# FP4 feed-forward stages: the clamp and the addition of the rounding on GpSimd instead of VectorE

## The chip, the cores and the metric

The kernel runs on one core of a Trainium2 chip. The core has TensorE (matrix products, 128x128), VectorE (DVE in the rows), ScalarE (ACT), GpSimd (POOL) and SyncE (SP, which here issues DMAs only). They run their own instruction streams and meet at semaphores. The metric is the device time of one execution in microseconds; lower is better.

## The reference, cut to what matters

The program is a chain of blocks on an activation x of 4 x 1024 rows of 256 numbers: an FP4 feed-forward, a local attention over 32 rows, the FP4 feed-forward again, an expert feed-forward, a causal attention, and the expert feed-forward again. Only the two FP4 feed-forwards are touched. Each computes

```
x = x + 0.5 * ffn(layernorm(x))
def fp4_quant_dequant(x):            # blocks of 16 along the last axis
    scale = max(max(abs(xb)) / 6, 1e-12)
    xn = xb / scale
    q = GRID[searchsorted(MID, abs(xn))] * sign(xn) * scale   # 0 .5 1 1.5 2 3 4 6
def ffn(x):
    gate = fp4(x) @ fp4(w_gate).T ; y = fp4(x) @ fp4(w_up).T    # 256 -> 704
    h = silu(gate) * y
    return fp4(h) @ fp4(w_down).T                                # 704 -> 256
```

So two things are quantised in the running loop: the normalised x, and the gated product h. Rounding to the FP4 grid is done without a table: the float's exponent bits, with one bit of the mantissa set, give a number ("magic") proportional to the spacing of the grid at that place; it is clamped below at 1.5 and multiplied by 2**22; adding it to the value and subtracting it again rounds the value to that spacing.

## The kernel before, in words

The 4096 rows lie as 32 tiles of 128 rows; four tiles make a group (8 groups a stage). x stays in SBUF for the whole program. There is no planner: each engine has its own instruction stream, written out by hand in `fp4_ffn` as a function `step(n, g, s, end)` for tile n, and semaphores order the engines against each other. The functions of one step:

- TensorE, step n: transposes the quantised h of tile n (L555), computes gate and up for tile n+2 (L535, eight matmuls each), then the down product of tile n (L569). In the second step of a group (j = 1) it also transposes the next group's x (L524), one half ahead of the down product and one behind it. The gate matmuls of tile n+2 wait until the product h of tile n+1 has been read out of PSUM (semaphore `h_ok`); the transposes wait for `h_quant` of tile n.
- ScalarE, step n: copies the transposed h, computes silu of tile n+2, in some steps copies transposed x or normalises a group.
- VectorE, step n: at j = 0 first rounds the next group's normalised x (`x_rounding`, four instructions of 128x1024: L177, L180, L182, L189); at j = 2 takes statistics of x two groups ahead (`x_stats`); at j = 3 computes block scales of that x (`x_scales`). Then `make_h(n + 2)`: the product silu x up (L437), block maxima (L150), scale (L152), reciprocal (L154), division (L168), and the first part of the rounding, `fp4_round_up`: exponent bits (L177), clamp and scale (L180), addition (L182). Last it adds the down product of tile n to x (L472).
- GpSimd, step n: at j = 0 rescales the rounded x (`x_rescale`), at j = 2 computes 1/sqrt of the variance, at j = 3 divides x by its scales (`x_divide`); then `h_finish(n + 2)`: the subtraction (L496) and the multiplication with the block scales (L163), after which the tile counts as quantised (`h_quant`).

h has four buffers, magic (`hmagic`) two. So tile n+2 is made while TensorE works on step n and is used in step n+2. No DMA is issued in the stages' loops. The two calls are `fp4_ffn(ch, "f0_", True)` and `fp4_ffn(ch, "f1_", False)`; in the rows the tiles of both are named f_h, f_hmagic, f_hs, f_xn and so on.

Of the kernel before, what the change touches and what calls it, by code (L numbers as in the profile page):

```python
# [17 lines left out]
U32 = mybir.dt.uint32  # L18
I32 = mybir.dt.int32
ALU = mybir.AluOpType  # L20
# [15 lines left out]
XB, HB = GT * D // BLK, FF4 // BLK  # L36
# [7 lines left out]
RND = float(2 ** 22)  # L44
TIE = 1.0 - 2.0 ** -23
EXP_BITS, HALF_BIT = 0x7F800000, 0x00400000
# [11 lines left out]
def blocks(ap):  # L58
    return ap.rearrange("p (b k) -> p b k", k=BLK)


def by_block(small, nb):
    return small[:, 0:nb].unsqueeze(2).broadcast_to([P, nb, BLK])


class Chip:
# [39 lines left out]
    def sem(self, name):  # L106

        if name not in self.sems:
            self.sems[name] = self.ctx.enter_context(self.nc.semaphore(name))
        return self.sems[name]  # L110
# [12 lines left out]
def group_stats(ch, dve, g):  # L123

    nc = ch.nc
    for j in range(GT):
        nc.vector.bn_stats(ch.st6[:, j, :], ch.tile(g * GT + j))
    nc.vector.drain()
    for j in range(GT):
        nc.vector.bn_aggr(ch.mv[:, j, :], ch.st6[:, j, :])  # L130
    nc.vector.drain()
    return nc.vector.tensor_scalar(ch.veps[:, :], ch.mv[:, :, 1], EPS, None, ALU.add)
# [15 lines left out]
def fp4_scale(nc, src, nb, amax, sc, rinv, tie=True):  # L148

    nc.vector.tensor_reduce(amax[:, 0:nb], blocks(src), AX_X, ALU.max, apply_absolute_value=True)  # L150
    nc.vector.drain()
    nc.vector.tensor_scalar(sc[:, 0:nb], amax[:, 0:nb], 1.0 / 6.0, 1e-12, ALU.mult, ALU.max)  # L152
    nc.vector.drain()
    last = nc.vector.reciprocal(rinv[:, 0:nb], sc[:, 0:nb])  # L154
    if not tie:
        return last
    nc.vector.drain()
    return nc.vector.tensor_scalar(rinv[:, 0:nb], rinv[:, 0:nb], TIE, None, ALU.mult)
# [7 lines left out]
def fp4_divide(nc, a, nb, rinv):  # L166

    return nc.vector.scalar_tensor_tensor(out=blocks(a), in0=blocks(a), scalar=TIE, in1=by_block(rinv, nb),  # L168
                                          op0=ALU.mult, op1=ALU.mult)


def fp4_round_up(nc, a, magic):

    nc.vector.tensor_scalar(magic.bitcast(U32), a.bitcast(U32), EXP_BITS, HALF_BIT,  # L177
                            ALU.bitwise_and, ALU.bitwise_or)
    nc.vector.drain()
    nc.vector.tensor_scalar(magic, magic, 1.5, RND, ALU.max, ALU.mult)  # L180
    nc.vector.drain()
    return nc.vector.tensor_tensor(a, a, magic, ALU.add)  # L182


def fp4_round(nc, a, magic):

    fp4_round_up(nc, a, magic)
    nc.vector.drain()
    return nc.vector.tensor_tensor(a, a, magic, ALU.subtract)  # L189


def prepare(ch, x, w_gate, w_up, w_down, a):
# [174 lines left out]
def fp4_ffn(ch, name, first):  # L367
# [6 lines left out]
    nc, ps = ch.nc, ch.ps  # L374
# [3 lines left out]
    with ExitStack() as ctx:  # L378
# [5 lines left out]
        h = ch.sb(name + "h", [P, 4, FF4], ctx=ctx)  # L384
        hmagic = ch.sb(name + "hmagic", [P, 2, FF4], ctx=ctx)
        hs = ch.sb(name + "hs", [P, 4, 3, HB], ctx=ctx)
        hT = ch.sb(name + "hT", [P, FC, P], ctx=ctx)
        sem = lambda s: ch.sem("fp4_" + s)
# [3 lines left out]
        stats, rstd_ok, x_scaled, x_div, x_round, x_quant = map(  # L392
            sem, ("stats", "rstd", "x_scaled", "x_div", "x_round", "x_quant"))
        x_turned, x_stored = sem("x_turned"), sem("x_stored")
        gate_ok, up_ok, silu_ok, h_ok, h_round, h_quant = map(
            sem, ("gate", "up", "silu", "h", "h_round", "h_quant"))
        h_turned, h_stored, down_ok, x_added = map(sem, ("h_turned", "h_stored", "down", "x_added"))
        xn_flat = xn[:, :, :].rearrange("p t d -> p (t d)")
        block = ctx.enter_context(nc.Block())
# [1 line left out]
        def turns(eng, body):  # L401

            with eng.Fori(0, TURNS - 1) as i:
                for s in range(STEPS):
                    body(i * STEPS + s, i * 2 + s // GT, s, False)
            for s in range(STEPS):
                body((TURNS - 1) * STEPS + s, (TURNS - 1) * 2 + s // GT, s, s >= GT)

        def exists(n, k):

            return not isinstance(n, int) or n + k < TILES

        def has(g, k):

            return not isinstance(g, int) or g + k < GROUPS

        @block.vector
        def _(dve):
            def x_stats(g):
                dve.sem_inc(ch.fence, 1)  # L420
                group_stats(ch, dve, g)
                nc.vector.tensor_scalar(nmean[:, :], ch.mv[:, :, 0], -1.0, None, ALU.mult).then_inc(stats, 1)

            def x_scales(g):

                dve.wait_ge(xn_ok, g + 1)
                fp4_scale(nc, xn_flat, XB, xs[:, 0, :], xs[:, 1, :], xs[:, 2, :]).then_inc(x_scaled, 1)

            def x_rounding(g):
                dve.wait_ge(x_div, g + 1)  # L430
                fp4_round(nc, xn_flat, xmagic[:, :]).then_inc(x_round, 1)

            def make_h(n, buf, first_two=False):

                dve.wait_ge(up_ok, n + 1)
                dve.wait_ge(silu_ok, n + 1)
                nc.vector.tensor_tensor(h[:, buf, :].rearrange("p (b n) -> p b n", b=2),  # L437
                                        sg[:, :].rearrange("p (b n) -> p b n", b=2),
                                        ps[:, UP:UP + 2, 0:FH], ALU.mult).then_inc(h_ok, 1)
                nc.vector.drain()  # L440
                s = hs[:, buf, :, :]
                fp4_scale(nc, h[:, buf, :], HB, s[:, 0, :], s[:, 1, :], s[:, 2, :], tie=False)
                nc.vector.drain()
                if not first_two:
                    dve.wait_ge(h_quant, n - 1)
                fp4_divide(nc, h[:, buf, :], HB, s[:, 2, :])
                nc.vector.drain()
                fp4_round_up(nc, h[:, buf, :], hmagic[:, buf % 2, :]).then_inc(h_round, 1)

            if first:  # L450
                dve.wait_ge(ch.loaded_x, 16 * BATCHES)
            x_stats(0)
            x_scales(0)
            x_rounding(0)
            dve.sem_inc(h_turned, 1)
            x_stats(1)
            make_h(0, 0, True)
            x_scales(1)
            make_h(1, 1, True)

            def step(n, g, s, end):
                j = s % GT
                if j == 0 and has(g, 1):
                    x_rounding(g + 1)
                if j == 2 and has(g, 2):
                    x_stats(g + 2)
                if j == 3 and has(g, 2):
                    x_scales(g + 2)
                if exists(n, 2):
                    make_h(n + 2, (s + 2) % 4)  # L470
                dve.wait_ge(down_ok, n + 1)
                nc.vector.scalar_tensor_tensor(out=ch.tile(n), in0=ps[:, DOWN, 0:D], scalar=0.5,  # L472
                                               in1=ch.tile(n), op0=ALU.mult, op1=ALU.add
                                               ).then_inc(x_added, 1)
            turns(dve, step)

        @block.gpsimd
        def _(pool):
            def rstd(g):
                pool.wait_ge(stats, g + 1)  # L480
                group_rstd(ch)
                nc.gpsimd.drain()
                nc.gpsimd.tensor_tensor(shift[:, :], nmean[:, :], ch.rstd[:, :], ALU.mult).then_inc(rstd_ok, 1)

            def x_divide(g):
                pool.wait_ge(x_scaled, g + 1)
                fp4_times(nc.gpsimd, xn_flat, XB, xs[:, 2, :]).then_inc(x_div, 1)

            def x_rescale(g):
                pool.wait_ge(x_round, g + 1)  # L490
                fp4_times(nc.gpsimd, xn_flat, XB, xs[:, 1, :]).then_inc(x_quant, 1)

            def h_finish(n, buf):

                pool.wait_ge(h_round, n + 1)
                nc.gpsimd.tensor_tensor(h[:, buf, :], h[:, buf, :], hmagic[:, buf % 2, :], ALU.subtract)  # L496
                nc.gpsimd.drain()
                fp4_times(nc.gpsimd, h[:, buf, :], HB, hs[:, buf, 1, :]).then_inc(h_quant, 1)

            rstd(0)  # L500
            x_divide(0)
            x_rescale(0)
            rstd(1)
            h_finish(0, 0)
            x_divide(1)
            h_finish(1, 1)

            def step(n, g, s, end):
                j = s % GT
                if j == 0 and has(g, 1):  # L510
                    x_rescale(g + 1)
                if j == 2 and has(g, 2):
                    rstd(g + 2)
                if j == 3 and has(g, 2):
                    x_divide(g + 2)
                if exists(n, 2):
                    h_finish(n + 2, (s + 2) % 4)
            turns(pool, step)
# [1563 lines left out]
```

## Time and profile before

| what | us |
|---|---|
| median of 3 runs | 2724.09 (2723.9 to 2727.89) |
| the profiled execution's own time | 2724.74 |
| its span, first to last instruction | 2722.9 |
| first FP4 stage, about | 80 to 390 of the span |
| second FP4 stage, about | 590 to 920 of the span |

A profile row names a line, an engine, an operation and the tiles it writes and reads, with times in us. "Span" is from the first to the last instruction of the profiled execution. A bracket at the end of a row gives the idle time of the engine ahead of the instruction and what ended it.

### The profile page before, as it was taken

The page shows a single profiled execution, that of the slowest core. Times are in us where ns is not written, and L with a number is a line of the kernel's source. Part 1 is how long each engine was busy: PE and PEld are TensorE (multiplying, and loading weights), DVE is VectorE, ACT ScalarE, POOL GpSimd, SP SyncE. Part 2 cuts the span into 40 slices and gives each one's busy share as a digit, 9 for nine tenths or more (in the row PEclk, how much of TensorE's full clock was granted, in tenths as well). Part 3 has the DMA queues.
Part 4 walks back from the last instruction along what each step waited for, and adds up shares of the span by engine and source line. Part 5 has one row for each costly group of instructions (what it writes and reads, how often), then busy time and mean ns, then how long its engine had stood idle before and what let it go on. Part 6 is the DMA issues. An engine that isn't in the chain of part 4 may idle for free. (4 is left out here: it accounts for less than half of the span.)

```text
span 2722.9 us, 42612 instructions
## 1 busy us (share of the span) xinstructions
PE 2155.3 (79%) x11491; PEld 1393.5 (51%) x11492; DVE 1867.6 (69%) x3754; ACT 897.4 (33%) x1736; POOL 879.3 (32%) x880
## 2 busy tenths in 40 slices
PE   1699986668999748889868588888888966588885
PEld 1466655335666646667656233333333355466664
DVE  5689866028998675667978566667666447666687
ACT  1222212012222222333337154555455523233332
POOL 1344431004444465556325200000000026555551
PEclk9999995559999758999979599999999985699998
DMA  4000000200000232223325522313322005122234
GB/s 151 1 0 0 0 1 0 37 9 1 0 0 0 89 130 70 79 77 93 114 63 147 76 35 38 48 25 47 48 33 40 1 13 186 57 77 79 79 111 143
DMA packets 105536, 149.76 MB, mean 55 GB/s; under 512 B 19110, under 2 KB 75724, under 8 KB 104908
## 3 DMA queue, kind: packets, MB, share of 16 engines
q1 hardware_dynamic: 85696, 98.14, 15.9%
q0 software_dynamic: 17472, 48.80, 5.6%
q8 instruction: 71, 1.16, 0.2%
q10 hardware_dynamic: 2252, 1.29, 0.2%
q14 instruction: 45, 0.37, 0.0%
HBM read 100.71 MB, written 47.20 MB: 54 GB/s over the span
## 5 line engine op out<-in xcount | busy, mean ns | idle before, releaser
L1798 DVE TENSOR_REDUCE t_nm<-ps 128x1 f32<-128x512 f32 (+3 forms) x768 | 396.5, 553 | 176.3 <-PE ps L1880 116.2
L1860 ACT ACTIVATE t_E<-ps 128x1024 f32<-128x1024 f32 (+3 forms) x384 | 306.0, 810 | 286.6 <-PE ps L1904 189.8
L1328 PE MATMUL ps<-m_w,m_xT 128*128 (+1 forms) x1248 | 349.0, 415 | 0.1
L1877 PE MATMUL ps<-t_Ks,t_Qs 96*128 96x512 bf16 (+3 forms) x768 | 249.1, 351 | 83.4 <-DVE t_nm L1798 38.1
L1328 PEld LDWEIGHTS ps<-m_w,m_xT 128*128 128x128 f32 x1248 | 223.7, 190 | 55.4 <-issue 4.8
L1877 PEld LDWEIGHTS ps<-t_Ks,t_Qs 96*128 96x128 bf16 x768 | 73.2, 98 | 314.6 <-DVE t_nm L1798 262.9
L535 PE MATMUL ps<-wgT,f_xT 128*128 128x352 f32 x512 | 180.3, 499 | 38.3 <-DVE f_h L437 36.2
L1901 PE MATMUL ps<-t_Qs,t_Ks 98*128 98x512 bf16 (+3 forms) x768 | 206.3, 335 | 5.0 <-DMA t_Qs<-t_mT 3.4
L1784 POOL COPY t_Va<-t_V 128x128 f32 (+1 forms) x64 | 16.2, 299 | 591.7 <-DVE t_mp L1809 591.2
L1348 PE MATMUL ps<-m_w,m_hT 128*128 (+1 forms) x1248 | 203.2, 299 | 0.7 <-DVE m_hT L1427 0.7
L496 POOL TENSOR_TENSOR f_h<-f_h,f_hmagic 128x704 f32<-128x704 f32 x64 | 108.2, 1690 | 288.8 <-DVE f_h L182 288.8
L569 PE MATMUL ps<-wdT,f_hT 128*128 128x256 f32 (+1 forms) x768 | 193.0, 394 | 7.4 <-DVE X L472 5.4
L1279 POOL DMA_INDIRECT m_picked_out<-m_y,m_dst_row x144 | 142.8, 991 | 145.9 <-DVE m_y L1443 139.2
L1415 DVE TENSOR_TENSOR m_ab<-ps,m_b 128x512 f32<-128x512 f32 x208 | 143.2, 689 | 63.6 <-issue 52.8
L1379 ACT ACTIVATE m_ab<-m_ab 128x256 f32<-128x256 f32 x208 | 86.9, 418 | 265.5 <-DVE m_ab L1415 187.6
L569 PEld LDWEIGHTS ps<-wdT,f_hT 128*128 128x128 f32 (+1 forms) x768 | 140.8, 191 | 54.5 <-issue 27.7
L1348 PEld LDWEIGHTS ps<-m_w,m_hT 128*128 128x128 f32 x1248 | 164.1, 192 | 4.7 <-DVE m_hT L1427 0.9
L1918 PE MATMUL ps<-t_E,t_Va 128*32 128x512 f32 (+3 forms) x1536 | 163.2, 499 | 0.0
L535 PE MATMUL ps<-wuT,f_xT 128*128 128x352 f32 x512 | 162.9, 461 | 0.0
L1269 POOL DMA_INDIRECT m_xg<-m_rows,m_src_row x144 | 140.8, 978 | 59.1 <-issue 44.4
L535 PEld LDWEIGHTS ps<-wgT,f_xT 128*128 128x128 f32 x512 | 99.4, 204 | 94.8 <-issue 50.0
L1386 ACT ACTIVATE m_hT<-ps 128x256 fp32r<-128x256 f32 x208 | 80.1, 385 | 199.5 <-PE ps L1338 117.3
(277 smaller groups left out, 4031.6 us busy)
## 6 DMA issues: line engine op xcount, KB each, us to landing
m_yl<-m_picked_out SPq DMA_DIRECT2D x64, 256.0 KB, 2.8
m_raw<-in_L_ffn_rw SPq DMA_DIRECT2D x48, 256.0 KB, 3.2
t_parts<-t_qkv_part SPq DMA_DIRECT2D x64, 192.0 KB, 2.8
t_Qs<-t_parts SPq DMA_DIRECT2D x96, 128.0 KB, 4.4
t_Ks<-t_parts SPq DMA_DIRECT2D x96, 128.0 KB, 6.6
m_rows<-m_xn SPq DMA_DIRECT2D x16, 512.0 KB, 4.2
m_xg<-m_rows POOLq DMA_DIRECT2D x64, 128.0 KB
X<-in_L_attn_x SPq DMA_DIRECT2D x4, 1024.0 KB, 12.7
```

What stands on the lines that cost most here:

```text
L535: last = nc.tensor.matmul(ps[:, bank + half, 0:FH], xT[:, par, c, j * P:(j + 1) * P], w[:, c, half * FH:(half + 1) * FH], start=c == 0, st ...
L569: last = nc.tensor.matmul(ps[:, DOWN, 0:D], hT[0:rr, r, :], ch.wdT[0:rr, r, :], start=r == 0, stop=r == FC - 1)
L1269: nc.gpsimd.indirect_dma_start(out=xg[:, i % RING, :], out_offset=None, in_=rows[:, :], in_offset=bass.IndirectOffsetOnAxis(ap=src_row[:, ...
L1279: nc.gpsimd.indirect_dma_start(out=picked_out[:, :], out_offset=bass.IndirectOffsetOnAxis(ap=dst_row[:, i:i + 1], axis=0), in_=y[:, i % RI ...
L1328: last = nc.tensor.matmul(ps[:, H1 + u, :], xT[:, u, kx, k, :], of_expert(w1, kw, e, k), start=n == 0, stop=n == 3 * DC - 1)
L1348: last = nc.tensor.matmul(ps[:, OUT + u, 0:D], hT[:, u, kh, f, :], of_expert(w2, kw, e, f), start=n == 0, stop=n == 3 * FK - 1)
L1415: tt(ab[:, u, :], ps[:, H1 + u, :], row_of(b1, e), ALU.add).then_inc(ab_ok, 1)
L1798: nc.vector.tensor_reduce(dst, ps[:, MAXB + k % 2, 0:n], AX_X, ALU.max, negate=True).then_inc(max_ok, 1)
L1860: nc.scalar.activation(E[:, s % NPB, :, 0:n], ps[:, bank:bank + 2, 0:n], ACT.Exp, scale=float(HD) ** -0.5).then_inc(e_ok, 1)
L1877: last = nc.tensor.matmul(o[:, 0:n], Qs[0:STACK, c, h, qb * P:(qb + 1) * P], Ks[0:STACK, c, h, k0:k0 + n], start=True, stop=not diag)
L1901: last = nc.tensor.matmul(o[:, 0:n], Ks[:, c, h, kb * P:(kb + 1) * P], Qs[:, c, h, q0:q0 + n], start=True, stop=not diag)
L1918: last = nc.tensor.matmul(ps[h * WIN:(h + 1) * WIN, YB, off:512], Va[:, c, kb, h * VW:h * VW + WIN], E[:, (2 * k + h // 2) % NPB, h % 2, 0 ...
```

## The change

`fp4_round_up` is split in two: `fp4_exponent` (exponent bits, on VectorE) and `fp4_snap` (clamp, addition, subtraction, on the engine it is given). For x and for the weights both run on VectorE in the same order as before. For h, VectorE ends with the exponent bits; GpSimd does clamp, addition and subtraction, then the multiplication as before. VectorE's wait for the tile two before (`h_quant`) stands ahead of the exponent bits instead of ahead of the division. GpSimd increments a fence semaphore once in each `h_finish`.

```diff
-def fp4_round_up(nc, a, magic):
-    nc.vector.tensor_scalar(magic.bitcast(U32), a.bitcast(U32), EXP_BITS, HALF_BIT,
-                            ALU.bitwise_and, ALU.bitwise_or)
+def fp4_exponent(nc, a, magic):
+    return nc.vector.tensor_scalar(magic.bitcast(U32), a.bitcast(U32), EXP_BITS, HALF_BIT,
+                                   ALU.bitwise_and, ALU.bitwise_or)
+
+def fp4_snap(eng, a, magic):
+    eng.tensor_scalar(magic, magic, 1.5, RND, ALU.max, ALU.mult)
+    eng.drain()
+    eng.tensor_tensor(a, a, magic, ALU.add)
+    eng.drain()
+    return eng.tensor_tensor(a, a, magic, ALU.subtract)
+
+def fp4_round(nc, a, magic):
+    fp4_exponent(nc, a, magic)
     nc.vector.drain()
-    nc.vector.tensor_scalar(magic, magic, 1.5, RND, ALU.max, ALU.mult)
-    nc.vector.drain()
-    return nc.vector.tensor_tensor(a, a, magic, ALU.add)
-
-def fp4_round(nc, a, magic):
-    fp4_round_up(nc, a, magic)
-    nc.vector.drain()
-    return nc.vector.tensor_tensor(a, a, magic, ALU.subtract)
+    return fp4_snap(nc.vector, a, magic)
...
             def make_h(n, buf, first_two=False):
...
+                fp4_divide(nc, h[:, buf, :], HB, s[:, 2, :])
+                nc.vector.drain()
                 if not first_two:
                     dve.wait_ge(h_quant, n - 1)
-                fp4_divide(nc, h[:, buf, :], HB, s[:, 2, :])
-                nc.vector.drain()
-                fp4_round_up(nc, h[:, buf, :], hmagic[:, buf % 2, :]).then_inc(h_round, 1)
+                fp4_exponent(nc, h[:, buf, :], hmagic[:, buf % 2, :]).then_inc(h_exp, 1)
...
             def h_finish(n, buf):
-                pool.wait_ge(h_round, n + 1)
-                nc.gpsimd.tensor_tensor(h[:, buf, :], h[:, buf, :], hmagic[:, buf % 2, :], ALU.subtract)
+                pool.wait_ge(h_exp, n + 1)
+                pool.sem_inc(ch.fence, 1)
+                fp4_snap(nc.gpsimd, h[:, buf, :], hmagic[:, buf % 2, :])
                 nc.gpsimd.drain()
                 fp4_times(nc.gpsimd, h[:, buf, :], HB, hs[:, buf, 1, :]).then_inc(h_quant, 1)
```

## Rows read from the trace of the kernel before

**Rows 1.** The page's engines: busy us (share of the span) x instructions.
```profile
PE 2155.3 (79%) x11491; PEld 1393.5 (51%) x11492; DVE 1867.6 (69%) x3754; ACT 897.4 (33%) x1736; POOL 879.3 (32%) x880
```

**Rows 2.** Instructions on f_h: xcount, duration ns min/median/max, first and last start us.
```profile
L437 DVE TENSOR_TENSOR f_h<-f_silu,ps x64: 873/879/889, 94.3 to 903.8; 128x704 f32<-128x704 f32 x64
L150 DVE TENSOR_REDUCE f_hs<-f_h x64: 885/886/887, 95.3 to 904.8; 128x44 f32<-128x704 f32 x64
L168 DVE SCALAR_TENSOR_TENSOR f_h<-f_h,f_hs x64: 891/892/895, 97.0 to 906.5; 128x704 f32<-128x704 f32 x64
L177 DVE TENSOR_SCALAR f_hmagic<-f_h x64: 526/527/529, 98.0 to 907.5; 128x704 uint32<-128x704 uint32 x64
L182 DVE TENSOR_TENSOR f_h<-f_h,f_hmagic x64: 891/891/894, 99.2 to 908.7; 128x704 f32<-128x704 f32 x64
L496 POOL TENSOR_TENSOR f_h<-f_h,f_hmagic x64: 1669/1678/2057, 100.1 to 909.7; 128x704 f32<-128x704 f32 x64
L163 POOL TENSOR_TENSOR f_h<-f_h,f_hs x64: 1384/1387/1651, 102.0 to 911.5; 128x704 f32<-128x704 f32 x64
```

**Rows 3.** The same view of f_hs (two rows) and of f_hmagic (one).
```profile
L152 DVE TENSOR_SCALAR f_hs<-f_hs x64: 185/202/1158, 96.2 to 905.8; 128x44 f32<-128x44 f32 x64
L154 DVE RECIPROCAL f_hs<-f_hs x64: 427/428/429, 96.5 to 906.0; 128x44 f32<-128x44 f32 x64
...
L180 DVE TENSOR_SCALAR f_hmagic<-f_hmagic x64: 526/527/529, 98.6 to 908.1; 128x704 f32<-128x704 f32 x64
```

**Rows 4.** Timeline about one x rounding: start us, duration us, engine, line, what.
```profile
744.21 1.67 POOL L496 TENSOR_TENSOR f_h<-f_h,f_hmagic 128x704 f32<-128x704 f32 x1 [3.76 <-DVE f_h L182]
744.38 2.04 DVE L177 TENSOR_SCALAR f_xmagic<-f_xn 128x1024 uint32<-128x1024 uint32 x1
746.02 1.65 POOL L163 TENSOR_TENSOR f_h<-f_h,f_hs 128x704 f32<-128x704 f32 x1
746.50 1.72 DVE L180 TENSOR_SCALAR f_xmagic<-f_xmagic 128x1024 f32<-128x1024 f32 x1
...
750.73 0.88 DVE L437 TENSOR_TENSOR f_h<-f_silu,ps 128x704 f32<-128x704 f32 x1
750.90 1.93 POOL L163 TENSOR_TENSOR f_xn<-f_xn,f_xs 128x1024 f32<-128x1024 f32 x1 [3.23 <-DVE f_xn L189]
...
751.76 2.60 PE L535 MATMUL ps<-wgT,f_xT 128*128 128x352 f32 x8 [2.73 <-DVE f_h L437]
```

**Rows 5.** Timeline: the second stage's first x rounding inside the loop.
```profile
634.18 1.65 POOL L163 TENSOR_TENSOR f_h<-f_h,f_hs 128x704 f32<-128x704 f32 x1
634.66 2.25 DVE L182 TENSOR_TENSOR f_xn<-f_xn,f_xmagic 128x1024 f32<-128x1024 f32 x1
```

**Rows 6.** Timeline of TensorE over two steps without x rounding.
```profile
760.44 0.82 PE L555 MATMUL ps<-ident,f_h 128*128 128x128 f32 x6
...
769.00 0.88 PE L555 MATMUL ps<-ident,f_h 128*128 128x128 f32 x6
...
772.09 2.53 PE L535 MATMUL ps<-wuT,f_xT 128*128 128x352 f32 x8
...
777.33 0.88 PE L555 MATMUL ps<-ident,f_h 128*128 128x128 f32 x6
```

**Rows 7.** Timeline of VectorE: first and last L182 in the loops' x roundings (7 a stage).
```profile
111.84 2.37 DVE L182 TENSOR_TENSOR f_xn<-f_xn,f_xmagic 128x1024 f32<-128x1024 f32 x1
...
344.93 1.22 DVE L182 TENSOR_TENSOR f_xn<-f_xn,f_xmagic 128x1024 f32<-128x1024 f32 x1
...
860.75 1.22 DVE L182 TENSOR_TENSOR f_xn<-f_xn,f_xmagic 128x1024 f32<-128x1024 f32 x1
```

**Rows 8.** GpSimd's only tensor_scalar and a copy of that width, columns as in Rows 2.
```profile
L1283 POOL TENSOR_SCALAR m_half_b<-m_b x2: 874/876/877, 1026.1 to 2349.2; 128x256 f32<-128x256 f32 x2
...
L1993 POOL COPY t_y<-t_V x32: 402/404/597, 2187.8 to 2224.0; 128x256 f32 x32
```

**Rows 9.** Timeline of TensorE in the first stage, behind an x rounding.
```profile
154.07 5.03 PE L535 MATMUL ps<-wgT,f_xT 128*128 128x352 f32 x8 [2.75 <-DVE f_h L437]
```

More of the change, by code:

```diff
@@ L394, in fp4_ffn @@
         x_turned, x_stored = sem("x_turned"), sem("x_stored")
-        gate_ok, up_ok, silu_ok, h_ok, h_round, h_quant = map(
-            sem, ("gate", "up", "silu", "h", "h_round", "h_quant"))
+        gate_ok, up_ok, silu_ok, h_ok, h_exp, h_quant = map(
+            sem, ("gate", "up", "silu", "h", "h_exp", "h_quant"))
         h_turned, h_stored, down_ok, x_added = map(sem, ("h_turned", "h_stored", "down", "x_added"))
```

## The prediction, before the changed kernel had run

> **What bounds the kernel now.** I read the page's table of engines first, then the two FP4 stages (about 80 to 390 us and 600 to 920 us) tile by tile. Over the whole span GpSimd is busy 32% and VectorE 69% [rows 1], which invites moving work from one to the other; but the change touches 64 tiles of two stages, so only those stages count. The next view is the list of instructions on the gated tile [rows 2, 3]: VectorE spends 0.88 + 0.89 + 0.20 + 0.43 + 0.89 + 0.53 + 0.53 + 0.89 us on one, GpSimd 1.68 + 1.39. The timeline [rows 4] shows a stage that two engines bound together. TensorE's step for one tile, start of the transposes to the next start, is 777.33 - 769.00 = 8.33 us, with no idle time in it [rows 6]. Once in four tiles VectorE puts the rounding of the next group's normalised input (four instructions on xn, "the x rounding") ahead of the next tile's product L437, and TensorE then idles 2.73 us for that product [rows 4]. A group of four tiles so takes 37.7 us in the second stage ((860.75 - 634.66) / 6) and 38.85 us in the first ((344.93 - 111.84) / 6), measured from one x rounding to the next [rows 5, 7].
>
> The same rows show a second thing, which decides the forecast: VectorE and GpSimd hold each other up. The x rounding's L177 begins at 744.38, during GpSimd's subtraction (744.21 to 745.88), and ends at 746.42, 0.54 us after GpSimd does; the L180 behind it begins during GpSimd's multiplication and ends at 748.22, 0.55 us after that one's end at 747.67 [rows 4]. It is not only the fast tensor_scalar: an addition with two SBUF inputs, L182 at 634.66, stays until 636.91, 1.08 us after the multiplication that ran beside it ended at 635.83 [rows 5]. GpSimd pays too: its multiplication takes 1.65 us there against 1.39 undisturbed [rows 2, 4]. So VectorE's tensor_scalars and its two-input instructions on SBUF wait for the end of a GpSimd instruction, get in between two of them, and delay the second. By that 0.26 us for a hold of 0.55, GpSimd loses what the hold exceeds about 0.3 us by. The product L437 (one input from PSUM), the reduction and the reciprocal never stretch [rows 2, 3].
>
> **The change, part by part.** VectorE loses L180 and L182 on the gated tile: 0.53 + 0.89 and two gaps of 0.08 (746.42 to 746.50 [rows 4]), 1.58 us a tile, 101 us over 64. GpSimd gains an addition, taken at the 1.68 us of the subtraction of that shape [rows 2], a clamp, and two drain gaps of 0.15 (745.88 to 746.02 [rows 4]). The clamp is a two-operation tensor_scalar, 128x704; the nearest row is GpSimd's only tensor_scalar, 128x256, one operation, 0.876 us [rows 8]. Scaled by width that is 2.4 us; scaled like the copy of the same width (0.404 us [rows 8]) it would be 1.1 us; if the second operation cost a whole second pass, 4.1 us. I take 2.0: the 0.876 row lies a little above what an addition costs, so a little above 1.68. A gated tile's chain on GpSimd becomes 2.0 + 1.68 + 1.68 + 1.39 + 3 x 0.15 = 7.2 us where it was 3.2.
>
> The Trainium skill (GPSIMD Engine Reference, section "Engine selection") says that one-input elementwise work on GpSimd runs at roughly line rate and only two-input work at half speed; the 0.876 us row disagrees, and no run here shows the clamp itself. By that rule the clamp would take about half of the addition's 1.68 us (an estimate); the case "cheap clamp" below comes near it.
>
> The moved wait (on the tile two before being quantised, now ahead of the exponent bits) costs nothing: TensorE's step needed that tile earlier still. The added semaphore increment on GpSimd is cheap beside these terms. x path and weights keep their order, and no DMA is touched.
>
> What the longer chain meets: TensorE's product for a gated tile is ready 772.09 + 2.53 - 769.00 = 5.6 us into the step that makes it [rows 6], and the tile's transposes open the step after next, 8.33 + 8.33 - 5.65 = 11.0 us later. VectorE needs 0.88 + 0.89 + 0.20 + 0.43 + 0.89 + 0.53 and five gaps, 4.2 us; the hand-over 0.2 to 0.3; GpSimd 7.2; 11.7 us in all. So even undisturbed the tile comes late, and nothing is undisturbed: GpSimd is now busy nearly all the time, so VectorE's L152, L168 and L177 on the next tile and all four x rounding instructions meet it.
>
> A walk through one group, zero being the end of GpSimd's last multiplication on tile 1. The x rounding starts right behind tile 1's exponent bits, so its four instructions fall one each on tile 1's four GpSimd instructions.
> - Its last ends at 1.07; tile 2's product follows, GpSimd rescales x until 3.2, tile 2's exponent bits are done at 5.3. GpSimd's 7.2 us run from 5.5; tile 3's L168 (0.75 us held) gets in once, +0.45: tile 2 done at 13.15. TensorE, whose gate matmuls of tile 3 could start at 2.2, would be there at 2.2 + 8.7 = 10.9 (751.76 to 760.44 [rows 4, 6]) and waits till 13.2.
> - Tile 4's product is ready 5.65 later, 18.85; with L168 held behind the rstd computation its exponent bits end at 23.35; GpSimd: 23.5 to 30.7; TensorE starts it at 30.8.
> - The scales of the next x (two small tensor_scalars, each held to the end of a GpSimd instruction) put tile 5's product at 29.3; GpSimd then divides x (1.93 [rows 4]) until 32.8; tile 5's L152 waits for that, exponent bits end at 34.9.
> - Tile 5's GpSimd chain runs beside the next x rounding: 35.1 + 7.2 + 0.25 + 0.25 + 0.77 (what each VectorE entry costs) = 43.6. That is the zero of the next group.
>
> So a group takes 43.6 us, with GpSimd idle only about 6 us in it, and no step of it bound by TensorE's 8.33. The stages have 12 such intervals, 233.1 + 226.1 = 459.2 us before [rows 5, 7], 523.2 after: +64.0. Edges, an estimate from the same rows: at each start the first tile's chain is 4.0 - 1.6 = 2.4 us longer and the first x rounding another 1.7 later; at each end five plain steps take about 9.2 instead of 8.33, +4.2: together 2 x 8.3 = +16.6. Clock: after an idle 2.75 us in the first stage eight gate matmuls took 5.03 us [rows 9], twice the normal 2.53 (granted clock at its lower level, 1.2 of 2.4 GHz), while after the same idle time in the second they did not; the first stage pays 1.2 us a group for it. TensorE will idle more (2.3 us and 4.5 us a group); I add 1.0 a group, +12. The sum is +92.6 on the profiled execution's 2724.7 (span 2722.9 and 1.8 around it), 2817 us; the median of the runs, 2724.1, is the same within 0.03%.
>
> **Rivals.**
> - Cheap clamp, 1.1 us. The same walk gives 39.0 to 40.4 us a group: 12 x 40 - 459 = +21, edges +10, clock at most +6: 2735 to 2775. For it: the copy row; against: the tensor_scalar row.
> - Dearer: a clamp of 4.1 us lies three times a group on the chain, +6.2 x 12 = 74 more; or the clock stays low through one step a group that lies on the chain (tile 4's, some 5 us), +60. 2860 to 2900. For it: rows 9; against: the second stage.
> - Faster: the entries cost little because the instructions interleave, and the x rounding, no longer held up, frees TensorE's 2.73 us. A group falls to TensorE's own 34.8 us (37.5 less 2.7): 459 - 12 x 34.8 = 41 us gained, 2685. It decides at the 11.0 us above: the chain must fit, so the clamp must be under 1.2 us and no entry may wait. Rows 4 and 5 speak against it.
> - No effect: only if both sides just cancel, a chain at 11 us with the x rounding as late as now: 2720 to 2729.
>
> **How the numbers follow.** Forecast (2775 to 2860): 0.62; cheap clamp 0.16, of which 0.01 within 0.2%; dearer 0.13; faster 0.07; no effect 0.02. A measurement tells about 0.2% (5 us) from no change: faster 0.07, same 0.03, slower 0.90. The range takes in most of the cheap and part of the dear cases: 2750 to 2880.
>
> **What would show it.** After, the timeline should show GpSimd back to back on a gated tile with a clamp near 2 us, VectorE's L168 and the exponent bits longer than 0.89 and 0.53 where they meet it, x rounding lasting about 9 us instead of 6.4, TensorE waiting for GpSimd's multiplication at its transposes (it never does in the steady part now), and x roundings 43 to 44 us apart. Wrong it is if the clamp is near 1 us, if the VectorE durations don't stretch, or if the intervals stay at 38 us or fall.

## The result and the profile after

The changed kernel takes 2823.5 us (median of 4 runs, 2820.0 to 2827.0) against 2724.0 (4 runs): ratio 1.0365, 95% interval 1.0344 to 1.0386. It is 99.5 us slower; the forecast was 2817. Its profiled execution took 2820.0 us, span 2818.2, 95.3 more than before.

The page of the changed kernel, against [rows 1]: VectorE loses 20 us of busy time where 91 us of instructions (101 with the gaps between them) were taken from it, and GpSimd gains 292. The columns of the two groups are busy us, mean ns | idle time of the engine just before, and what ended it.

```profile
PE 2177.7 (77%) x11491; PEld 1409.2 (50%) x11492; DVE 1847.1 (66%) x3626; ACT 895.7 (32%) x1736; POOL 1171.8 (42%) x1008
...
L183 POOL TENSOR_SCALAR f_hmagic<-f_hmagic 128x704 f32<-128x704 f32 x64 | 165.9, 2593 | 120.7 <-DVE f_hmagic L174 120.6
...
L561 PE MATMUL ps<-ident,f_h 128*128 128x128 f32 (+1 forms) x384 | 64.8, 313 | 116.2 <-POOL f_h L163 116.2
```

The new wait is the last row: TensorE idles 116 us ahead of its transposes, for GpSimd's multiplication. Its wait for the product L437, 36 us before, is down to 2 us (L442). The view of the tiles f_h, f_hs and f_hmagic (duration ns min/median/max), answering to [rows 2, 3]:

```profile
L152 DVE TENSOR_SCALAR f_hs<-f_hs x64: 185/1014/1565, 95.8 to 1000.0; 128x44 f32<-128x44 f32 x64
L168 DVE SCALAR_TENSOR_TENSOR f_h<-f_h,f_hs x64: 891/1488/2025, 96.6 to 1000.7; 128x704 f32<-128x704 f32 x64
L174 DVE TENSOR_SCALAR f_hmagic<-f_h x64: 526/527/1552, 97.5 to 1002.4; 128x704 uint32<-128x704 uint32 x64
...
L183 POOL TENSOR_SCALAR f_hmagic<-f_hmagic x64: 2557/2559/2714, 98.3 to 1003.1; 128x704 f32<-128x704 f32 x64
L185 POOL TENSOR_TENSOR f_h<-f_h,f_hmagic x64: 1665/1674/2063, 101.0 to 1005.8; 128x704 f32<-128x704 f32 x64
L187 POOL TENSOR_TENSOR f_h<-f_h,f_hmagic x64: 1665/1680/2482, 102.8 to 1007.6; 128x704 f32<-128x704 f32 x64
L163 POOL TENSOR_TENSOR f_h<-f_h,f_hs x64: 1383/1384/1852, 104.6 to 1009.5; 128x704 f32<-128x704 f32 x64
```

The clamp takes 2.56 us. VectorE's small scale instruction went from 0.20 to a median of 1.01 us and its division from 0.89 to 1.49. By the means of the 64 tiles these two and the exponent bits are 1.1 us a tile longer, so of the 1.58 us a tile that VectorE was relieved of, 1.1 came back as waits. The timeline about one x rounding, against [rows 4]:

```profile
765.36 2.71 POOL L183 TENSOR_SCALAR f_hmagic<-f_hmagic 128x704 f32<-128x704 f32 x1 [2.31 <-DVE f_hmagic L174]
765.42 1.26 DVE L174 TENSOR_SCALAR f_xmagic<-f_xn 128x1024 uint32<-128x1024 uint32 x1
...
766.76 0.69 DVE L183 TENSOR_SCALAR f_xmagic<-f_xmagic 128x1024 f32<-128x1024 f32 x1
767.52 1.22 DVE L185 TENSOR_TENSOR f_xn<-f_xn,f_xmagic 128x1024 f32<-128x1024 f32 x1
768.22 2.05 POOL L185 TENSOR_TENSOR f_h<-f_h,f_hmagic 128x704 f32<-128x704 f32 x1
768.82 2.53 DVE L187 TENSOR_TENSOR f_xn<-f_xn,f_xmagic 128x1024 f32<-128x1024 f32 x1
770.42 2.47 POOL L187 TENSOR_TENSOR f_h<-f_h,f_hmagic 128x704 f32<-128x704 f32 x1
771.28 0.87 DVE L442 TENSOR_TENSOR f_h<-f_silu,ps 128x704 f32<-128x704 f32 x1
...
773.03 1.38 POOL L163 TENSOR_TENSOR f_h<-f_h,f_hs 128x704 f32<-128x704 f32 x1
...
774.47 1.54 PE L561 MATMUL ps<-ident,f_h 128*128 128x128 f32 x6 [4.85 <-POOL f_h L163]
...
775.80 4.58 PE L541 MATMUL ps<-wgT,f_xT 128*128 128x352 f32 x8
...
777.20 0.53 DVE L174 TENSOR_SCALAR f_hmagic<-f_h 128x704 uint32<-128x704 uint32 x1
...
784.27 1.38 POOL L163 TENSOR_TENSOR f_h<-f_h,f_hs 128x704 f32<-128x704 f32 x1
...
786.40 0.82 PE L561 MATMUL ps<-ident,f_h 128*128 128x128 f32 x6
...
792.28 0.89 DVE L442 TENSOR_TENSOR f_h<-f_silu,ps 128x704 f32<-128x704 f32 x1 [1.66 <-PE ps L541]
...
805.53 0.88 PE L561 MATMUL ps<-ident,f_h 128*128 128x128 f32 x6 [1.32 <-POOL f_h L163]
...
817.34 1.38 POOL L163 TENSOR_TENSOR f_h<-f_h,f_hs 128x704 f32<-128x704 f32 x1
...
818.78 1.54 PE L561 MATMUL ps<-ident,f_h 128*128 128x128 f32 x6 [4.85 <-POOL f_h L163]
```

GpSimd runs back to back from clamp to multiplication (765.36 to 774.41), TensorE waits 4.85 us for the end of it, and behind that idle time the gate matmuls take 4.58 us instead of 2.5 (granted clock 0.54 over them, so mostly at the lower of its two levels, 1.2 GHz). This repeats every 44.3 us (774.47 to 818.78).

Where the 95.3 us are, by the starts of the x rounding's addition and the ends of the stages: twelve groups 44.05 us long instead of 38.27, +69.4; what lies ahead of the first and behind the last of them in the two stages, +29.0; the rest of the program, -3.1.

### The profile page after: what moved, and what is told of

Read it like the earlier page. It is cut to its first block and busy times, and to the rows that moved or that the text cites. A ratio compares the mean times of both kernels' runs of the same rounds, so it can differ in the third digit from the quotient of the medians.

```text
span 2818.2 us, 42676 instructions
## 1 busy us (share of the span) xinstructions
PE 2177.7 (77%) x11491; PEld 1409.2 (50%) x11492; DVE 1847.1 (66%) x3626; ACT 895.7 (32%) x1736; POOL 1171.8 (42%) x1008
## 5 line engine op out<-in xcount | busy, mean ns | idle before, releaser
L183 POOL TENSOR_SCALAR f_hmagic<-f_hmagic 128x704 f32<-128x704 f32 x64 | 165.9, 2593 | 120.7 <-DVE f_hmagic L174 120.6
L541 PE MATMUL ps<-wgT,f_xT 128*128 128x352 f32 x512 | 196.8, 536 | 3.8 <-DVE f_h L442 2.0
L561 PE MATMUL ps<-ident,f_h 128*128 128x128 f32 (+1 forms) x384 | 64.8, 313 | 116.2 <-POOL f_h L163 116.2
L137 POOL TENSOR_TENSOR rstd<-veps,minus_half 128x4 f32<-128x4 f32 x32 | 38.4, 1201 | 276.0 <-DVE f_nmean L427 173.3
```

What stands on the lines that cost most here:

```text
L183: eng.tensor_scalar(magic, magic, 1.5, RND, ALU.max, ALU.mult)
L541: last = nc.tensor.matmul(ps[:, bank + half, 0:FH], xT[:, par, c, j * P:(j + 1) * P], w[:, c, half * FH:(half + 1) * FH], start=c == 0, st ...
```

## The experiments

Each is compared with the kernel before on the same chip; a group's time is the settled distance of x roundings (37.5 us in the second stage of the kernel before, 44.3 in the changed kernel). The expectations say "the port" for what the rows show: a VectorE instruction that runs beside a GpSimd one is held back by it. The runs show the holds and not what part of the chip makes them. "Chain" is a gated tile's way from product to transposes, "occupancy" the time for which GpSimd is taken, whatever for.

| kernel | us | ratio, 95% interval | group, us |
|---|---|---|---|
| e2_no_clamp | 2721.6 | 1.0003, 0.9986 to 1.0020 | 37 to 40 |
| e1_clamp_on_vector | 2755.5 | 1.0115, 1.0087 to 1.0143 | 41.0 |
| e3_clamp_behind | 2769.5 | 1.0171, 1.0143 to 1.0198 | 41.1 |
| e9_after_deep | 2788.8 | 1.0239, 1.0210 to 1.0268 | 42.5, 43.0 |
| e7_product_first | 2736.2 | 1.0058, 1.0036 to 1.0080 | 38 to 39 |
| e12_before_deep_first | 2739.1 | 1.0074, 1.0049 to 1.0099 | 38.0, 40.5 |
| e11_clampvec_deep_first | 2744.6 | 1.0085, 1.0058 to 1.0112 | 38 to 41 |
| e15_pow_behind | 2758.4 | 1.0135, 1.0107 to 1.0162 | 41.0 |
| e17_pow_in_chain | 2793.1 | 1.0263, 1.0230 to 1.0295 | 42.2 to 43.0 |
| e16_pow_deep | 2766.6 | 1.0165, 1.0135 to 1.0195 | 40.85 |
| e18_no_clamp_deep | 2729.1 | 1.0028, 1.0015 to 1.0042 | 37 to 40 |

**Without the clamp.**

```diff
-                fp4_snap(nc.gpsimd, h[:, buf, :], hmagic[:, buf % 2, :])
+                a, m = h[:, buf, :], hmagic[:, buf % 2, :]
+                nc.gpsimd.tensor_tensor(a, a, m, ALU.add)
+                nc.gpsimd.drain()
+                nc.gpsimd.tensor_tensor(a, a, m, ALU.subtract)
```

> The changed kernel with the clamp of the gated tile left out altogether (that part of the rounding is not computed), so VectorE keeps its relief of 1.58 us a tile and GpSimd's chain is 5.1 us. Chain theory: the clamp's 2.56 us plus a gap, a little less than three times a group on the chain, were the loss: 2705 to 2740 us. Rival, the port (VectorE held up by a busier GpSimd is the loss): most of it stays, since additions hold VectorE up as well: above 2770 us.

Measured 2721.6: without the clamp on GpSimd the whole loss, 102 us, is gone. What is left is the exchange of 91 us of VectorE instructions for one addition a tile on GpSimd, and it is worth nothing either way. The trace shows where the relief went: beside the longer GpSimd work the x rounding's four instructions take 2.15 + 2.00 + 2.25 + 1.23 us (medians) instead of 2.05 + 1.72 + 1.23 + 1.23, so TensorE's idle time for the product only falls from 2.73 to 2.24 us.

**Clamp back on VectorE.** As above, and in `make_h`, behind the exponent bits:

```diff
...
+                nc.vector.drain()
+                nc.vector.tensor_scalar(m, m, 1.5, RND, ALU.max, ALU.mult).then_inc(h_exp, 1)
```

> The changed kernel with the clamp taken back to VectorE; the addition stays on GpSimd. Chain theory (a gated tile's time on GpSimd must fit between its product and TensorE's transposes two steps later): GpSimd's chain falls from 7.7 to 5.1 us, it fits again, and the time goes back to 2720 to 2750 us. Rival, VectorE's work (the stages follow VectorE's busy time): VectorE still does 0.97 us a tile less than in the kernel before, 62 us over 64 tiles, so about 2665 us. Rival, the addition (two GpSimd additions are too many): 2780 or more.

Measured 2755.5, just above the chain theory's range and far from what VectorE's work would give. Two thirds of the loss go (68 of 101 us). In the groups TensorE waits for the product again, 2.4 us, no longer than before (2.73), but now a set of eight gate matmuls ran at the lower clock 16 times against 8 before (the sets of the two stages that took more than 3.5 us):

```profile
769.22 5.03 PE L547 MATMUL ps<-wgT,f_xT 128*128 128x352 f32 x8 [2.40 <-DVE f_h L442]
```

A settled group stayed 3.5 us too long: 2.4 of them are these matmuls (5.03 us instead of 2.60), and 1.0 is a wait for GpSimd at the transposes that is still there. So the chain theory's 5.1 us do not quite fit, and the larger part of what is left is the clock.

**The clamp off the chain.** In the kernel before:

```diff
                 fp4_times(nc.gpsimd, h[:, buf, :], HB, hs[:, buf, 1, :]).then_inc(h_quant, 1)
+                nc.gpsimd.drain()
+                nc.gpsimd.tensor_scalar(spare[:, :], spare[:, :], 1.5, 1.0, ALU.max, ALU.mult)
+                nc.gpsimd.drain()
```

> The kernel before, with one more GpSimd clamp of 128x704 on a spare tile behind each gated tile's last multiplication, after the semaphore that hands the tile on: GpSimd's work as with a clamp, but off the chain. Chain theory alone: GpSimd has the idle time, 2724 to 2740 us. Port theory alone: VectorE, which has no idle time in these stages, is stretched by the GpSimd instruction beside it as in the changed kernel, 0.5 to 1.4 us a tile: 2755 to 2815 us.

Measured 2769.5: +47 us for GpSimd work whose result nothing uses. So the chain alone is not the loss.

**Three steps of lead.** The changed kernel, with tile n+3 made in step n, `hmagic` with four buffers, and the x steps moved one step ahead with it:

```diff
-                if exists(n, 2):
-                    make_h(n + 2, (s + 2) % 4)
+                if exists(n, 3):
+                    make_h(n + 3, (s + 3) % 4)
...
```

> The changed kernel with the gated tiles made three steps ahead of their use instead of two (four buffers of the rounding constant, the x steps moved with them); work and engines unchanged. Chain theory: TensorE no longer waits for GpSimd, a group falls from 44 us to what GpSimd needs for its own instructions, 39 to 41 us: 2740 to 2775 us. Rival, GpSimd's occupancy and the port set the pace already: 2805 us or more.

Measured 2788.8, between the two: 34 of 101 us come back. TensorE no longer waits for h at its transposes, but a group stays at 42.7. Its row over 180 us of the second stage (busy us of PE, PEld, DVE, ACT, POOL, then granted clock, DMA share, GB/s):

```profile
700.00:880.00 180.00, 156.53 (x615) 105.27 (x612) 155.79 (x193) 40.90 (x93) 153.30 (x84) 0.96 0.00 0
```

GpSimd is busy 153.3 of 180, which is 36.4 us a group, and with some 20 gaps of 0.15 it is occupied for 39.4 of 42.7 us. The waits of the same 180 us (us in total, times, longest) show what still holds the group up:

```profile
ACT f_xn L599 <- POOL f_shift L488: 40.1, 4, 10.3
POOL f_hmagic L183 <- DVE f_hmagic L174: 18.9, 11, 2.3
PE ps L580 <- ACT f_hT L625: 12.2, 4, 3.3
```

GpSimd still waits for VectorE's exponent bits. And once a group TensorE idles up to 3.3 us ahead of its down product for ScalarE's copies of the transposed h: these stand on ScalarE behind the normalisation of x, which waits up to 10.3 us for the shift that GpSimd makes from the inverse deviation. The lead freed the gated tile from GpSimd's queue, but not the next x.

**Port or occupancy.** Two powers of a 128x4 tile (2.16 us together) touch almost no data. In e15 they stand where e3 has its clamp; in e17 and e16 (with three steps of lead) they replace the clamp in the changed kernel, whose clamp is then left out.

```diff
+                for _ in range(2):
+                    nc.gpsimd.tensor_tensor(spare[:, :], spare[:, :], ch.minus_half[:, :], ALU.pow)
+                    nc.gpsimd.drain()
```

> The kernel before, with two powers of a 128x4 tile (about 1.0 us each, the instruction that makes the inverse deviation) behind each gated tile's last multiplication, in the place of the clamp of e3_clamp_behind: about 2.3 us of GpSimd time a tile instead of 2.7, but with nearly nothing to read or write. Port theory (e3 lost 47 us because the clamp keeps VectorE from the port): most of the loss goes, 2722 to 2735 us. Rival, GpSimd's occupancy (what queues behind the added instruction on GpSimd is late): about 2.3 / 2.7 of e3's loss, 2755 to 2768 us.

> The changed kernel with the clamp left out and the two powers in its place, ahead of the addition: the tile's chain on GpSimd is as long as in the changed kernel within 0.4 us, but the clamp's hold on the port is gone. If the chain alone were the loss, 2790 to 2815 us; if the port alone, as without the clamp, 2720 to 2735. With three steps of lead the changed kernel got back 34 of its 101 us, so I expect the chain's share of about that, 2750 to 2780.

> The same with tiles made three steps ahead: chain and the clamp's hold on the port both out of the way, GpSimd's occupancy as in e9_after_deep within 0.4 us a tile. If chain and port are all there is to the loss: 2715 to 2740 us, at most 0.6% above the kernel before. If GpSimd's occupancy sets the pace: 2765 to 2790.

Measured 2758.4, 2793.1 and 2766.6. e15 and e16 fall on the rival's side, e17 lies where the chain alone would put it and above the 2750 to 2780 that I expected; my reading of e9 as "34 us chain, the rest port" falls with them. Time on GpSimd costs even without data: 38 us of e3's 47, and 73 of the changed kernel's 99.5. (A power does not hold VectorE's tensor_scalars: in e17 one of 128x1024 that runs inside a power, at 150.79, takes 0.68 us, as undisturbed.) The remaining 27 us or so are the clamp's own holds and the 0.4 us by which two powers are shorter, not told apart. The timeline of e15 shows how idle GpSimd time was not free:

```profile
760.31 2.16 POOL L502 TENSOR_TENSOR f_spare<-f_spare,minus_half 128x4 f32<-128x4 f32 x2 [0.16 <-issue]
...
762.62 1.93 POOL L163 TENSOR_TENSOR f_xn<-f_xn,f_xs 128x1024 f32<-128x1024 f32 x1
762.82 2.48 DVE L168 SCALAR_TENSOR_TENSOR f_h<-f_h,f_hs 128x704 f32<-128x704 f32 x1
...
775.09 5.03 PE L542 MATMUL ps<-wgT,f_xT 128*128 128x352 f32 x8 [3.16 <-DVE f_h L438]
```

The powers push the multiplication that divides x (762.62) under VectorE's L168, which takes 2.48 us instead of 0.89; the tile comes late, TensorE's idle time grows from 2.73 [rows 4] to 3.16 us, and the next eight matmuls run at the lower level (granted clock 0.51; 5.03 us instead of 2.60), in twelve of the fourteen groups, wholly or in part. A displaced instruction, a port wait and the clock make 3.5 us a group of it, and 2.4 of these are the clock: the 38 us are GpSimd's time only in the sense that it set this off.

**Without the clamp, three steps of lead.** The edits of e2 and e9 together.

> The changed kernel with the clamp left out (not replaced) and tiles made three steps ahead. With the clamp, three steps of lead still left a group at 42.7 us, with the two powers 40.85. If that is GpSimd's own time (some 38 and 36 us of instructions and gaps a group, and what VectorE's entries add), a group without it needs about 27 us of GpSimd and is set by TensorE and VectorE again, 36 to 38.5 us: 2700 to 2730 us. If the deeper order itself costs, as in e12_before_deep_first, 2735 or more.

Measured 2729.1, at the upper end of the range. With the lead the same, GpSimd time of 2.7, 2.3 and 0 us more a tile gives 2789, 2767 and 2729: once the gated tile has slack, the time still grows with GpSimd's. That GpSimd's occupancy alone sets the group is not shown, since in e9 it also waits for VectorE and holds up ScalarE (above). GpSimd's row here is 114.6 busy of 180 us, as in e2, and TensorE's wait for the product is back (11.2 us of 180):

```profile
700.00:880.00 180.00, 168.54 (x679) 115.11 (x678) 147.31 (x210) 45.17 (x101) 114.61 (x75) 0.96 0.00 0
```

**Three tries at a faster kernel.** e7 takes the next tile's product ahead of the x rounding; e12 does that with three steps of lead; e11 does both with the clamp on VectorE.

```diff
+                early = j == 0 and has(g, 1)
-                if j == 0 and has(g, 1):
+                if early:
+                    product(n + 2, (s + 2) % 4)
                     x_rounding(g + 1)
...
```

> The kernel before, with VectorE doing the next tile's product ahead of the x rounding instead of behind it. TensorE's idle 2.7 us for that product goes, but the tile itself is finished no earlier, so TensorE waits up to 2 us for the tile at its transposes instead: a gain of at most 1 us a group, 2706 to 2722 us. Rival, TensorE's idle time is the loss and all of it comes back: 14 x 2.7 = 38 us, 2685.

> The kernel before with both: product ahead of the x rounding, and tiles made three steps ahead. TensorE then waits for neither product nor tile, and VectorE's own instructions with their port waits set the pace, 36 to 37 us a group instead of 37.7: 2695 to 2718 us. Rival, TensorE sets the pace at 34.8 us a group: 2680.

> Clamp on VectorE, addition and subtraction on GpSimd, product ahead of the x rounding, tiles made three steps ahead. VectorE does 0.97 us a tile less than in the kernel before and the chain has a step of slack. If only the chain and the late product cost in the run with the clamp on VectorE, the group falls to TensorE's 35 us or little above: 2680 to 2705. Port theory: an addition more on GpSimd holds VectorE up for as much as it relieves it: 2715 to 2745.

All three are slower than the kernel before, by 0.6 to 0.9%: misses, though e11 lies at the upper end of its rival's range. In e7 and e12 TensorE's idle time for the product moved to the down product, which waits for VectorE's addition to x (in 180 us, 12.4 and 12.1 us, up to 3.4 at a time). None of the runs beats the kernel before; e2, which leaves out the clamp, equals it.

**The clamp by itself (e14).** A stage of its own, put in behind the second FP4 stage: GpSimd's clamp beside small VectorE instructions.

> The kernel before with a probe between the second FP4 stage and the expert stage: GpSimd alone does tensor_scalars of one and two operations and copies at 256 and 704 columns; then three clamps (two phases) and three multiplications of two tiles (two phases) of 128x704 run while VectorE issues small instructions of 128x8 one after another, tensor_scalars in the first and third phase, two-input tensor_tensors in the second and fourth. The time of the whole is not of interest. If GpSimd holds the port for its whole instruction, as rows of the kernel before show for an addition and a multiplication, each GpSimd instruction lets no small instruction end inside it: one long one of some 2.5 us per clamp and 1.7 per multiplication. If the clamp holds it only while it reads and while it writes, as the x rounding of the changed kernel suggests (one tensor_scalar held 0.6 us, the next and an addition not at all), small tensor_scalars run undisturbed in the middle of it, and the two-input ones are held only at its beginning. Price of the second operation: 2.56 us was measured with two; if the per-element cost is that of the one-operation row, one operation at 704 columns takes 2.4 us and the second operation little; if not, clearly less, about 1.9.

The tiles of the stage with GpSimd alone, one of 256 and one of 704 columns in each row (ns min/median/max; L2063 is one operation, L2065 two), and then the timeline of the same kernel (start us, duration us) with clamp and multiplication beside VectorE's 128x8 instructions, which take 0.17 us undisturbed:

```profile
L2063 POOL TENSOR_SCALAR probe_a<-probe_a x2: 881/1424/1967, 912.4 to 915.2; 128x256 f32<-128x256 f32 x1, 128x704 f32<-128x704 f32 x1
L2065 POOL TENSOR_SCALAR probe_a<-probe_a x2: 1073/1818/2562, 913.5 to 917.4; 128x256 f32<-128x256 f32 x1, 128x704 f32<-128x704 f32 x1
L2067 POOL COPY probe_a<-probe_b x2: 396/583/770, 914.7 to 920.0; 128x256 f32<-128x256 f32 x1, 128x704 f32<-128x704 f32 x1
```

```profile
921.01 2.56 POOL L2074 TENSOR_SCALAR probe_a<-probe_a 128x704 f32<-128x704 f32 x1 [0.19 <-DVEq L2090]
921.01 0.79 DVE L2093 TENSOR_SCALAR probe_d<-probe_c 128x8 f32<-128x8 f32 x1 [9.88 <-POOLq L2068]
921.88 0.17 DVE L2095 TENSOR_SCALAR probe_e<-probe_c 128x8 f32<-128x8 f32 x1
...
922.87 0.72 DVE L2095 TENSOR_SCALAR probe_e<-probe_c 128x8 f32<-128x8 f32 x1
...
936.54 2.56 POOL L2074 TENSOR_SCALAR probe_a<-probe_a 128x704 f32<-128x704 f32 x1 [7.55 <-DVEq L2090]
936.55 0.78 DVE L2098 TENSOR_TENSOR probe_d<-probe_c 128x8 f32<-128x8 f32 x1 [0.18 <-issue]
937.40 0.17 DVE L2100 TENSOR_TENSOR probe_e<-probe_c 128x8 f32<-128x8 f32 x1
...
949.94 5.28 POOL L2076 TENSOR_TENSOR probe_a<-probe_a,probe_b 128x704 f32<-128x704 f32 x3 [5.42 <-DVEq L2090]
949.95 1.68 DVE L2093 TENSOR_SCALAR probe_d<-probe_c 128x8 f32<-128x8 f32 x1 [0.19 <-issue]
...
966.44 5.28 POOL L2076 TENSOR_TENSOR probe_a<-probe_a,probe_b 128x704 f32<-128x704 f32 x3 [11.22 <-DVEq L2090]
966.45 1.68 DVE L2098 TENSOR_TENSOR probe_d<-probe_c 128x8 f32<-128x8 f32 x1 [0.18 <-issue]
```

One operation at 704 columns takes 1.97 us, the second adds 0.60. The clamp holds a VectorE tensor_scalar back in its first 0.79 us and again in its last 0.7 (922.87 to 923.59), and lets it through between; it holds a two-input one only at the beginning. A multiplication of the same size holds either kind for its whole 1.67 us.

## Why the prediction was right, step by step

**The mechanism held.** The walk put a group at 43.6 us; 44.05 was measured on average. With the same zero (the end of GpSimd's multiplication on tile 1, 774.41):

| event | walk | measured |
|---|---|---|
| x rounding ends | 1.07 | -3.06 |
| exponent bits of tile 2 done | 5.3 | 3.3 |
| TensorE starts tile 2 (786.40) | 13.2 | 12.0 |
| product of tile 4 begins (792.28) | 18.85 | 17.9 |
| TensorE starts tile 4 (805.53) | 30.8 | 31.1 |
| x divided | 32.8 | 32.95 |
| exponent bits of tile 5 done | 34.9 | 35.1 |
| zero of the next group | 43.6 | 44.3 |

The lateness at the transposes, the scales and tile 5's L152 held to the end of the division of x, and the x rounding's entries (0.15 + 0.38 + 0.80 us on GpSimd against 1.27) are there as walked. e2 and e9 bear it out from both sides.

**Two sizes were off, with opposite signs.** The clamp was taken at 2.0 us, by an addition of 256 columns that takes a little less than the 0.876 us row (busy us, mean ns, idle us ahead of it):

```profile
L1290 POOL TENSOR_TENSOR X<-X,m_half_b 128x256 f32<-128x256 f32 x64 | 47.4, 744 | 1.0
```

That is the price of one operation (1.97 us in e14). The clamp took 2.56: the row did not show that the second operation has a price, 0.60 by e14, and the sum put it at nothing. And the step "its four instructions fall one each on tile 1's four GpSimd instructions" failed: three of the x rounding's four ran beside the clamp alone, so it took 5.9 us (765.42 to 771.35), not 9, because the clamp holds VectorE only at its ends (e14). It ended 4.1 us ahead of the walk and tile 2's exponent bits 2.0 us ahead, of which TensorE could use only part, since it was itself slower there: its chain reached tile 2 at 12.0, while GpSimd was done at 11.2. So the wait of 2.3 us that the walk has at tile 2 is not there. Over the three legs the errors are -1.2, +1.5 and +0.4 us. That they nearly cancel, and that 2817 came so near to 2823.5, is luck; that the group is a chain through GpSimd, with these waits, is not.

**Intervals, edges, clock.** Intervals: +64.0 forecast, +69.4 measured. Edges: +16.6 forecast and +29.0 measured, clock included; the plain steps at the end take 9.27 us (walk: 9.2), but the last tile's transposes and down product ran at the lower clock, 1.54 and 5.66 us against 0.88 and 3.05 in the kernel before, which no term had:

```profile
1010.89 1.54 PE L561 MATMUL ps<-ident,f_h 128*128 128x128 f32 x6 [4.32 <-POOL f_h L163]
1013.44 5.66 PE L575 MATMUL ps<-wdT,f_hT 128*128 128x256 f32 x12 [1.00 <-ACT f_hT L618]
```

Clock: +12 was put in by judgement; one set of gate matmuls a group at the lower clock is there (18 sets in the two stages, 8 before), and in the settled group it costs about 0.75 us, the 12.0 less 11.2 above. Its worth in the whole was not measured by itself.

**The rivals.** The cheap clamp falls with 2.56 us. The rule of the Trainium skill (GPSIMD Engine Reference, "Engine selection"), that one-input work on GpSimd runs at roughly line rate, falls for this instruction: at 704 columns a copy takes 0.77 us and so follows it, a one-operation tensor_scalar, 1.97, does not. "Faster" falls on its own condition, since entries wait and the chain does not fit; e1 and e2 add that it did not come with a shorter chain either. "Dearer" falls with 2.56 us against its 4.1, and with the settled step of tile 4, whose matmuls ran at the upper level.

**What the prediction didn't see.** It priced the clamp only on the gated tile's chain and had no term for GpSimd time off it. e3 and e15 show that the kernel before has no room for such time: 2.3 to 2.7 us more a tile off the chain cost 38 to 47 us, a good part of it by TensorE's clock. How much of the 99.5 us is the chain, GpSimd's occupancy, the port and the clock stays open and is no plain sum: three steps of lead take back 34 us (e9), but each part changes where the others fall.

## What to carry to other kernels

An engine that is idle for half of a stage (GpSimd, busy 84.6 of 180 us in the kernel before) has room only if what it is given fits between the producer and the consumer of that tile, and if it pushes none of its own later work under an instruction of the engine that is to be relieved: walk one whole period with both engines before moving anything. Price an instruction by a row of the same operation, width and number of operations, or measure it alone first; here one 0.6 us second operation, three times in each of twelve groups, is 21 us, three times the forecast's error of 6.5, which was small in part because another step erred the other way. Where two engines hold each other up, a relief of one can be worth nothing (e2: 91 us of VectorE instructions gone, 2721.6 against 2722.1 us).

## What the runs showed of the hardware

- GpSimd's two-operation tensor_scalar of 128x704 holds VectorE's tensor_scalars back at its beginning (a 128x8 one takes 0.60 to 0.79 us beside it) and its end (0.72 us) only, two-input VectorE instructions at its beginning only (0.70 to 0.78 us); its two-input multiplication holds both for the whole 1.67 us (e14).
- The price of GpSimd instructions at 128x704: copy 0.77 us, tensor_scalar 1.97 with one operation and 2.56 with two (e14), addition 1.67 (changed kernel).
- The length of one idle time does not tell whether TensorE's clock falls behind it. After 2.73 us it stayed at its upper level in the second stage of the kernel before, and the next eight matmuls took 2.60 us [rows 4]; after 2.75 us in the first stage they took 5.03 [rows 9], and after 2.40 us in e1 5.03 as well. After 3.16 us in e15 and 4.85 us in the changed kernel they took 5.03 and 4.58. Which idle time lowers it is left open here.
